# First layer of a two-layer attention and experts kernel: TensorE turns the four inputs, then makes the scores

### What is the reference?

```python
q = _split_heads(Q @ Wq + bq)      # Q = layernorm(x), K = V = ctx_1024
k = _split_heads(K @ Wk + bk)
v = _split_heads(V @ Wv + bv)
scores = jnp.einsum('bhqd,bhkd->bhqk', q, k) / np.sqrt(HEAD_DIM)
attn = jax.nn.softmax(scores, axis=-1)
out = jnp.einsum('bhqk,bhkd->bhqd', attn, v)
out = out.transpose(0, 2, 1, 3).reshape(B, S, H * hd) @ Wo + bo
x = x + jnp.tanh(g_xattn[0]) * out
...
logits = _layernorm(x) @ Wr + br   # top 2 of 8 experts
```

### What was edited?

TensorE turns the four inputs at the head of a step, ahead of the scores and the first half of the probabilities. The products of q, k and the first half of v now stand between the two halves of the probabilities' turn, and the second half of v behind it. ScalarE's four copies of the turned inputs move ahead of its copies of v and of the first half of the probabilities. The waits move with their instructions; no work is added or removed. The second layer is untouched.

```diff
--- before.py
+++ after.py
@@ -1296,6 +1296,25 @@
                 def has(lag):
                     return k is not None or 0 <= off + lag < T
 
+
+                if has(2):
+                    after(act, xc_ps, n + 3)
+                if has(-1):
+                    after(act, oT_p, n)
+                if has(-3):
+                    after(act, hT_p, n - 2)
+                if has(2):
+
+                    after(act, proj, n + 2)
+                    act.copy(xT[:, :], psT[:, 0:P]).then_inc(xc_sb, 1)
+                    act.copy(cT[:, :, :, :], psT[:, P:2 * P].rearrange("p (b k) -> p b k", b=2).unsqueeze(2)
+                             .broadcast_to([P, 2, 2, SEQ])).then_inc(xc_sb, 1)
+                if has(-1):
+                    after(act, y_p, n - 1)
+                    act.copy(oT[:, :], psT[:, 2 * P:3 * P]).then_inc(oT_s, 1)
+                if has(-3):
+                    after(act, lg_p, n - 3)
+                    act.copy(hT[:, :], psT[:, 3 * P:4 * P]).then_inc(hT_s, 1)
                 if has(1):
 
                     after(act, proj, n + 2)
@@ -1307,26 +1326,6 @@
                         act.copy(dst, v).then_inc(vx_w, 1)
                 if has(0):
                     evacuate_probs(n, 0)
-
-                if has(2):
-                    after(act, xc_ps, n + 3)
-                if has(-1):
-                    after(act, oT_p, n)
-                if has(-3):
-                    after(act, hT_p, n - 2)
-                if has(2):
-
-                    after(act, proj, n + 2)
-                    act.copy(xT[:, :], psT[:, 0:P]).then_inc(xc_sb, 1)
-                    act.copy(cT[:, :, :, :], psT[:, P:2 * P].rearrange("p (b k) -> p b k", b=2).unsqueeze(2)
-                             .broadcast_to([P, 2, 2, SEQ])).then_inc(xc_sb, 1)
-                if has(-1):
-                    after(act, y_p, n - 1)
-                    act.copy(oT[:, :], psT[:, 2 * P:3 * P]).then_inc(oT_s, 1)
-                if has(-3):
-                    after(act, lg_p, n - 3)
-                    act.copy(hT[:, :], psT[:, 3 * P:4 * P]).then_inc(hT_s, 1)
-                if has(0):
                     evacuate_probs(n, 1)
                 if has(2):
 
@@ -1508,15 +1507,6 @@
                 def has(lag):
                     return k is not None or 0 <= off + lag < T
 
-                if has(1):
-                    after(pe, qx_w, 2 * n + 4)
-                    after(pe, kT_w, n + 2)
-
-                    after(pe, shifted, n + 1)
-                    score_products(True)
-                if has(0):
-                    turn_probs(n, off % 2, 0)
-
                 after(pe, xc_sb, upto(2 * n + 4, 2 * T))
                 after(pe, oT_s, upto(n - 1, T))
                 after(pe, hT_s, n - 3)
@@ -1531,8 +1521,14 @@
                 if has(-3):
                     after(pe, h_norm, n - 2)
                     pe.transpose(psT[:, 3 * P:4 * P], hn[:, :], ident[:, :]).then_inc(hT_p, 1)
+                if has(1):
+                    after(pe, qx_w, 2 * n + 4)
+                    after(pe, kT_w, n + 2)
+
+                    after(pe, shifted, n + 1)
+                    score_products(True)
                 if has(0):
-                    turn_probs(n, off % 2, 1)
+                    turn_probs(n, off % 2, 0)
                 if has(2):
                     after(pe, xc_sb, 2 * n + 6)
 
@@ -1541,9 +1537,11 @@
                     after(pe, vx_w, 2 * n + 4)
                     pe.matmul(psP[:, 0:P], wq_sb[:, :], xT[:, :], start=True, stop=True)
                     pe.matmul(psP[:, P:2 * P], wk_sb[:, :], cT[:, :, 0, :], start=True, stop=True)
-                    for b in range(2):
-                        m = pe.matmul(psP[:, (2 + b) * P:(3 + b) * P], cT[:, b, :, :], wv_sb[:, :], start=True, stop=True)
-                    m.then_inc(proj, 1)
+                    pe.matmul(psP[:, 2 * P:3 * P], cT[:, 0, :, :], wv_sb[:, :], start=True, stop=True)
+                if has(0):
+                    turn_probs(n, off % 2, 1)
+                if has(2):
+                    pe.matmul(psP[:, 3 * P:4 * P], cT[:, 1, :, :], wv_sb[:, :], start=True, stop=True).then_inc(proj, 1)
 
                 after(pe, o_norm, upto(n, T))
                 after(pe, y_s, upto(n - 1, T))
```

More of the change, by code:

```diff
@@ L1297, in has @@
                     return k is not None or 0 <= off + lag < T
-                if has(1):
-                    after(act, proj, n + 2)
[L1302 to L1307, removed]
-                if has(0):
-                    evacuate_probs(n, 0)
                 if has(2):
@@ L1328, in step @@
                     act.copy(hT[:, :], psT[:, 3 * P:4 * P]).then_inc(hT_s, 1)
+                if has(1):
+                    after(act, proj, n + 2)
+                    after(act, av, n)
+                    for h in range(2):
+                        rows = slice(h * SEQ, (h + 1) * SEQ)
+                        v = psP[rows, 2 * P:4 * P].rearrange("p (b g j h d) -> p (b g) j h d", b=2, g=G, j=2, h=2)[:, :, h, :, :]
+                        dst = vx[rows, (off + 1) % 2, :, :, :, h, 0:HD].rearrange("p b g h d -> p (b g) h d")
+                        act.copy(dst, v).then_inc(vx_w, 1)
                 if has(0):
+                    evacuate_probs(n, 0)
                     evacuate_probs(n, 1)
```

### What does the profiler show before the change?

The page is one execution under the profiler, slowest core; times in us unless marked ns, Lnnn a source line. Parts: engine busy times, 40 slices in busy tenths (PEclk is TensorE's granted clock), DMA queues, the critical chain, the costliest instruction groups (busy, mean ns, idle before and its releaser), DMA issues.

```text
span 1941.7 us, 53269 instructions
## 1 busy us (share of the span) xinstructions
PE 1686.3 (87%) x15277; PEld 1296.0 (67%) x15277; DVE 1425.1 (73%) x4476; ACT 1169.0 (60%) x3401; POOL 1013.4 (52%) x1504
## 2 busy tenths in 40 slices
PE   5989999940149994799999999999999999999997
PEld 4878888840038883677677777777777777677763
DVE  4889988868851113888888888888888888888771
ACT  4879988820014332366676667666766676667654
POOL 3333333320024434447766776677667766776564
PEclk9999999965569996699999999999999999999998
DMA  5100000000025572101110111011101110111000
GB/s 161 51 21 22 22 22 26 27 20 0 20 28 91 91 78 44 26 16 24 24 22 18 24 24 24 17 24 24 24 17 24 24 24 18 23 24 22 8 5 8
DMA packets 97222, 58.83 MB, mean 30 GB/s; under 512 B 17169, under 2 KB 91281, under 8 KB 97169
## 3 DMA queue, kind: packets, MB, share of 16 engines
q1 hardware_dynamic: 89360, 44.36, 7.9%
q0 software_dynamic: 6656, 13.64, 7.1%
q10 hardware_dynamic: 1152, 0.21, 0.1%
HBM read 44.28 MB, written 13.89 MB: 30 GB/s over the span
## 4 chain that ended last, share of the span: by engine, by line
PE 68%; DVE 11%; ACT 6%; issue 5%; POOL 5%; DMA 3%; DVEq 2%; POOLq 0%; ACTq 0%; SPq 0%
PE psP L1650 22%; PE psO L1492 9%; PE psS L1724 7%; PE psR L1484 6%; PE psS L1640 5%; PE psS L1476 3%; PE psS L1612 3%; POOL arena L727 2%; DMA rows_in<-h_rows,token 2%; DVE arena L965 2%; ACT pT L1273 2%; PE psR L1622 2%; PE psO L1622 2%; PE psS L1672 2%; PE psP L1545 1%
## 5 line engine op out<-in xcount | busy, mean ns | idle before, releaser
L1650 PE MATMUL psP<-w,xsT 128*128 128x384 f16 x3072 | 541.2, 326 | 2.3 <-DVE aoT L1252 1.1
L1650 PEld LDWEIGHTS psP<-w,xsT 128*128 128x128 f16 x3072 | 298.5, 98 | 186.1 <-issue 1.4
L727 POOL TENSOR_TENSOR arena<-arena 128x512 f32<-128x512 f32 x192 | 341.0, 1776 | 35.4 <-POOL arena L727 20.8
L1381 ACT ACTIVATE arena<-psS,rwz 128x128 f32<-128x128 f32 x1024 | 278.8, 399 | 61.7 <-POOL zsum L733 34.8
L1492 PE MATMUL psO<-vx,pT 128*64 128x18 f32 x4096 | 240.2, 214 | 1.2 <-ACT pT L1273 1.2
L1492 PEld LDWEIGHTS psO<-vx,pT 128*64 128x64 f32 x4096 | 227.4, 141 | 5.0 <-issue 1.2
L1273 ACT COPY pT<-psR 128x512 f32<-128x512 f32 x256 | 151.4, 592 | 117.7 <-PE psR L1484 116.8
L673 POOL DMA_INDIRECT rows_in<-h_rows,token x80 | 75.7, 946 | 222.0 <-DVE token L1089 134.5
L1484 PE MATMUL psR<-ident,es 128*128 128x128 f32 x1024 | 168.8, 289 | 17.8 <-ACT pT L1273 17.3
L791 DVE TENSOR_REDUCE mx<-psS 128x16 f32<-128x1024 f32 x128 | 156.8, 1225 | 33.7 <-issue 14.9
L1724 PE MATMUL psS<-wo,aoT 128*128 128x512 f16 x768 | 179.3, 384 | 0.9 <-DVE aoT L1252 0.9
(11 more groups left out here) (302 smaller groups left out, 3258.6 us busy)
## 6 DMA issues: line engine op xcount, KB each, us to landing
ctok<-in_ctx_dram SPq DMA_DIRECT2D x128, 64.0 KB, 1.8
vdup<-in_ctx_dram SPq DMA_DIRECT2D x128, 64.0 KB, 3.2
expert_rows<-rows_out SPq DMA_DIRECT2D x40, 128.0 KB, 2.3
h_rows<-hres SPq DMA_DIRECT2D x32, 128.0 KB, 1.8
arena<-in_L_ffn_W_dram SPq DMA_DIRECT2D x32, 128.0 KB, 3.2
out_dram<-result SPq DMA_DIRECT2D x64, 64.0 KB, 2.5
fetched<-expert_rows,fetch_row POOLq DMA_INDIRECT x128, 3.5
rows_in<-h_rows,token POOLq DMA_INDIRECT x80, 4.0
```

The source lines that it names most:

```text
L727: pool.tensor_tensor(z[:, 0:4, :], z[:, 0:4, :], z[:, 4 * c:4 * c + 4, :], ALU.add).then_inc(z_half, 1)
L1381: w = act.activation(z[:, e, :], psS[:, c, (e % 4) * DM:(e % 4 + 1) * DM], ACT.Copy, scale=rwz[:, off % 2, e:e + 1])
L1650: w = pe.matmul(psP[:, 0:3 * DM], xsT[:, buffer, x_part, e, :], w16[:, w_part, e, :], start=(e == 0 and part == 0), stop=(e == E1 - 1 and ...
```

### How fast was the old version?

| | us |
|---|---|
| time, median of 3 runs (lowest, highest) | 1949.05 (1946.56, 1949.27) |
| profiled execution: time, span | 1943.45, 1941.7 |
| TensorE matmul busy (PE) | 1686.3 (87%) |
| VectorE busy (DVE) | 1425.1 (73%) |
| ScalarE busy (ACT) | 1169.0 (60%) |
| 230 to 430 us, first layer: PE, DVE, ACT busy | 176.29, 156.37, 148.41 |
| the same 200 us: granted TensorE clock | 0.94 |

### Faster or slower?

New time over old: 1.0501, so slower.

| us | before | after |
|---|---|---|
| time, median (lowest, highest) | 1947.8 (1945.75, 1949.27) | 2043.2 (2041.72, 2052.1) |
| profiled execution: time, span | 1943.45, 1941.7 | 2044.08, 2042.4 |
| ratio to before, 95% interval | | 1.0501 (1.0478 to 1.0523) |

The account below looks back on a forecast made before the run. The prediction took TensorE to set the pace in the first layer. Each step was to grow by 1.0 us, 64 us over 64 steps, taken as 60, giving 2009 us with a range of 1983 to 2036.

Parts of the forecast that it names:

- a wait that the new place makes: Head of the first-layer step: osb's turn, right behind the value products, leaves TensorE standing about 0.85 us.
- The step that failed: First-layer step sum: each step grows by 1.0 us, 64 us over 64 steps, with no term for the clock.
- The second term: Projections on TensorE overwrite what ScalarE's vx copies read, so they wait until 2.85: another 0.2 us idle.
- the step at full clock: First layer, from the end of one step's value products to the next: about 6.73 us, 1.0 us more than before.
- Taking 60 instead of 64 us: First layer while weights are split: other engines already stretch steps, so the 64 us over 64 steps is taken as 60.
- The gap that the change aims at: TensorE's 0.24 us wait before the probabilities' second turn for ScalarE's copy of the first; closing it would save 0.24 a step.
- The strongest way to the other side: First layer: osb and vx early enough to leave only the closed gap, 15 us less, 1934 us; chance of faster 0.05.

### Why was the prediction right about the direction and too low in size?

The change makes TensorE turn the four inputs at the head of a step and puts the products of q, k and half of v between the two halves of the probabilities' turn. It was forecast at 2009 us (1983 to 2036), 60 us more than before; it took 2043.2, 95 more.

**The main cause, as forecast, is a wait that the new place makes.** The third input, osb, is made by VectorE out of the value products that TensorE has only just ended. Before, scores and first turn stood between; now only two turns do, which hold TensorE's queue for 0.22 us. The products ended at 322.57 us, osb was ready at 323.62, and TensorE idled 0.74 us before it in that step and 0.93 in the one before (forecast 0.85). With that turn fed from xn instead, which is long ready, and nothing else changed, the kernel took 1961.25 us: 82 of the 95 us went away. With the turns of osb and hn put back behind the first turn of the probabilities and the rest of the change kept, it took 1942.08 us, faster than before by 0.23%.

**The step that failed: the granted clock was taken as unchanged.** The forecast adds 1.0 us to each step, every price of it comes from rows at full clock, and the sum has no term for the clock. But before the change TensorE was busy 163.5 of the 170 us from 230 to 400 us at clock 1.00, and after it 144.0 of the same 170 at 0.92: with the new idle time the clock falls to its lower level, 1.2 of 2.4 GHz, again and again, 78.5 us in the layer where it was 3.4. Six useless turns put into the wait for osb left the full-rate step at 7.06 us, brought the clock back to 1.00 and the time down by 22.5 us, to 2020.68. That kernel lies 12 us above the forecast and inside its range; what put the change outside is the clock. With the osb turn fed from xn, 1961.25 us, the layer also has only 10.2 us at half rate, so this kernel and the one with the six turns differ by the wait and hardly by the clock: 59 us. So the 82 us are 22.5 us of clock and about 59 us of the wait itself (0.93 us a step over 64 steps). The Trainium skill, TensorE: Matmul & The Clock Gate, section "What's actually happening", says that "the default state is throttled, and activity releases the throttle"; the traces agree, since with the added turns the half-rate time fell from 78.5 to 10.2 us.

**The second term was named and was real.** ScalarE now copies the four turned inputs ahead of v, so the projections, which overwrite the v that it still reads, wait: forecast 0.2 us, 0.30 to 0.33 in the rows. Taken away alone (v copied first) it brought nothing, 2047.31 us: two steps at full clock then took 13.58 us instead of 14.12, but the layer had 112.6 us at half rate instead of 78.5. Taken away with the wait for osb filled it brought 13.2 us by the medians, 2007.53 against 2020.68, and 19 by the ratios to before. Clock 22.5, osb 59 and vx 13 make 95, the whole of the loss, but that they add up so closely is partly chance: they were measured on different kernels, and against the variant with the two late turns put back, 1942.08 us, which has neither wait and in which the gap stays closed, the change loses 101 us.

**A second miss, in size alone: the step at full clock.** It was forecast at 6.73 us and was 7.06. The sum had scores at 1.32 us after the value products and they came at 1.48; ScalarE's copies at 1.50 and they came at 1.63; the projections at 2.85 and they came at 3.09; the last copy of the probabilities ended at 5.06 and not 4.93. Most of these handovers between engines cost a little more than was counted, and every second step is 0.16 us longer than the other. Taking 60 instead of 64 us because other engines stretch the steps in which weights are split was of the right kind: 32 steps there grew by 47.8 us, the later 31 by 51.7, and with the six useless turns, which hold the clock, by 34.0 and 41.2.

**The gap that the change aims at did close.** The 0.24 us before the second turn are gone, and with the two late turns put back the idea is worth 0.18 us a step in the second half of the layer. A part comes back behind it: the weight load of the value products now waits 0.20 us for ScalarE's copy of the second half, and TensorE's matmuls stand for 0.10 us (327.58 to 327.68). In the first half of the layer, with the two late turns put back, the steps are no shorter: 32 took 199.8 us, before 196.6. Why is open.

**The strongest way to the other side**, osb and vx both early enough to leave only the closed gap (1934 us), did not happen, because osb can't be earlier than the products that it is made of. It is what the variant with the two turns put back, 1942.08 us, comes near. osb could be somewhat earlier than it is: VectorE makes xres and lg, 0.24 and 0.16 us, ahead of it in each step, and the program drains the engine behind them. No run tried another order there.

One point about the four inputs going together. ScalarE's first copy starts behind the last of the four turns (323.84 + 0.27 = 324.11, copy at 324.20), though xn had been turned 1.3 us earlier (it starts at 322.50, 0.33 us long), because all four lie in one PSUM bank and the kernel waits for all. So the late osb held back xT and cT too. The Trainium skill, PSUM — Partial Sum Buffer, section "PSUM bank collisions raise a hardware error", asks to guard PSUM by bank and 32-partition quadrant, or simply by bank, and not by address; the turns fill all 128 partitions of the bank. No run here shows such an error, and the variant with the late turns therefore waits for the copies of xT and cT before it turns osb.

### What carries over to other kernels?

When a wait is filled by moving work, look at the place that the moved work leaves for each of its inputs: what is read there may have been made by the instruction just ahead. Split such a group by when its inputs are ready; here two of the four turns belong at the head and two do not, and these two, with ScalarE's copies of them, are the difference between 2043 and 1942 us. And when a change adds idle time to TensorE, price the clock too, from a stretch of the trace at half rate, and test a doubtful one by filling the wait with useless matmuls: what the time then falls by is the clock's.

### What was not expected of the hardware?

- With v copied first TensorE no longer waited for vx, but nothing got faster while the wait for osb was left (2047.31 against 2043.2 us, intervals of the ratios overlapping): the granted clock over 230 to 400 us fell from 0.92 to 0.85. TensorE then did its work in more half-rate time, 1.24 us for scores that take 0.73 at full rate.
- 0.82 us of useless matmuls in each step saved 22.5 us in all: 68.3 us less at half rate (78.5 - 10.2) were worth a third of their length. Idle time within the half-rate stretches is not the reason, as TensorE is busy in 76.0 of the 78.5 us. A likely one, which no run shows by itself: in the chain that ended last TensorE's work is 3.65 us of the 6.94 of a full-clock step (320.74 to 327.68), and the rest, VectorE's and ScalarE's, keeps its length at half rate (osb 0.29, a copy of the probabilities 0.59 us).
